# Attention output: TensorE transposes and ScalarE copies replaced by 32x32 block turns on VectorE

**Profiler page.** How to read it: one execution, slowest core, us unless ns; L and a number is a source line. 1 busy time by engine, 2 the same in 40 slices (tenths; PEclk the granted TensorE clock), 3 DMA queues, 4 the chain that set the end, 5 groups by cost and what they waited for, 6 DMA issues and landing times.

```text
span 560.6 us, 7134 instructions
## 1 busy us (share of the span) xinstructions
PE 446.9 (80%) x1968; PEld 279.1 (50%) x1968; DVE 319.6 (57%) x914; ACT 274.0 (49%) x519; POOL 106.7 (19%) x137
## 2 busy tenths in 40 slices
PE   2526867899889589996899489996899599989837
PEld 1223443455465456573466346573466346645524
DVE  5893336338964376459844286469945385445141
ACT  3213334536674376548374176447364476356433
POOL 5422000102512201215221201215121201210210
PEclk9956779798899889999799789999899789969969
DMA  6022505010504204201305104201306031100001
GB/s 232 1 49 64 166 15 116 8 44 2 115 3 141 79 15 101 87 1 35 80 0 165 54 20 95 87 1 40 75 1 191 27 73 42 40 3 2 24 15 37
DMA packets 18610, 32.87 MB, mean 59 GB/s; under 512 B 2416, under 2 KB 8944, under 8 KB 18184
## 3 DMA queue, kind: packets, MB, share of 16 engines
q1 hardware_dynamic: 16736, 27.15, 18.7%
q0 software_dynamic: 1040, 3.67, 2.0%
q10 hardware_dynamic: 816, 1.84, 0.9%
HBM read 7.40 MB, written 4.19 MB: 21 GB/s over the span
## 4 chain that ended last, share of the span: by engine, by line
PE 55%; DVE 15%; DMA 10%; ACT 10%; issue 6%; SPq 3%; POOL 0%; ACTq 0%; DVEq 0%; POOLq 0%
PE ps_w L287 18%; DMA xq<-ct 7%; PE ps_b L351 7%; PE ps_o L384 5%; PE ps_o L387 5%; PE ps_w L422 4%; PE ps_a L372 4%; ACT e L623 3%; DVE nmax L881 3%; SPq L227 2%; PE ps_w L280 2%; PE ps_a L376 2%; PE ps_b L358 2%; PE ps_w L317 2%; DMA aux_sb<-aux 2%
## 5 line engine op out<-in xcount | busy, mean ns | idle before, releaser
L881 DVE TENSOR_REDUCE nmax<-ps_b 128x2 f32<-128x308 f32 x256 | 110.5, 472 | 106.3 <-PE ps_b L351 101.7
L623 ACT ACTIVATE e<-ps_a 128x512 f32<-128x512 f32 x160 | 84.8, 609 | 41.1 <-PE ps_a L372 31.5
L351 PE MATMUL ps_b<-kb,xq 98*128 98x308 f32 x256 | 88.2, 408 | 16.3 <-DVE nmax L881 11.3
L372 PE MATMUL ps_a<-xq,kb 102*128 102x512 f32 x128 | 51.3, 486 | 36.9 <-DMA xq<-ct 27.0
L351 PEld LDWEIGHTS ps_b<-kb,xq 98*128 98x128 f32 x256 | 50.1, 204 | 56.8 <-DVE nmax L881 35.8
L1068 POOL TENSOR_TENSOR nm<-mv,minus_one 128x4 f32<-128x4 f32 x17 | 3.3, 195 | 305.2 <-DVE mv L798 305.2
L372 PEld LDWEIGHTS ps_a<-xq,kb 102*128 102x128 f32 x128 | 24.7, 211 | 53.5 <-issue 21.1
L627 ACT ACTIVATE osb<-ps_o 128x512 f32<-128x512 f32 x32 | 19.1, 598 | 64.0 <-PE ps_o L387 64.0
L384 PE MATMUL ps_o<-e,vr 128*128 128x512 f32 x64 | 40.9, 725 | 0.7 <-ACT e L623 0.7
L287 PE MATMUL ps_w<-w,x1t 128*128 128x256 f32 x128 | 37.5, 446 | 3.0 <-DVE vr L841 2.6
L387 PE MATMUL ps_o<-e,vm 128*32 128x512 f32 x256 | 39.0, 686 | 0.0
(11 more groups left out here) (120 smaller groups left out, 729.5 us busy)
## 6 DMA issues: line engine op xcount, KB each, us to landing
xq<-qh SPq DMA_DIRECT2D x64, 128.0 KB, 2.4
x_in<-x SPq DMA_DIRECT2D x9, 512.0 KB, 3.6
xq<-ql SPq DMA_DIRECT2D x32, 128.0 KB, 2.4
kb<-kb SPq DMA_DIRECT2D x4, 1020.0 KB
out<-rt POOLq DMA_DIRECT2D x7, 512.0 KB, 3.4
kr<-kr SPq DMA_DIRECT2D x4, 408.0 KB
w<-weights ACTq DMA_DIRECT2D x1, 1024.0 KB, 9.7
xq<-ct SPq DMA_DIRECT2D x64, 8.0 KB
```

Source lines behind the costliest of these rows:

```text
L351: pe.matmul(ps_b[:, u % 2, 0:2 * M].rearrange("p (a m) -> p a m", a=2), xq[0:ROW_MAX, par, g, P * j:P * j + P], kb[0:ROW_MAX, par, g, :, 0:M],
L372: done = pe.matmul(ps_a[:, n % 3, :], kb[0:ROWS, par, h // 2, h % 2, 0:M0], xq[0:ROWS, par, h // 2, :], start=True, stop=True)
L623: nc.scalar.activation(e[:, n % 10, :], ps_a[:, n % 3, :], ACT.Exp).then_inc(e_ready, 1)
L881: dve.tensor_reduce(nmax[:, u // 2, 2 * (u % 2):2 * (u % 2) + 2], ps_b[:, u % 2, 0:2 * M].rearrange("p (a m) -> p a m", a=2), AX_X, ALU.ma ...
```

**Timings so far.**

| | before |
|---|---|
| median of 3 runs | 559.44 us (558.48 to 561.49) |
| the profiled execution: its time, its span | 562.25 us, 560.6 us |
| TensorE matmul, busy | 446.9 us (80%), 1968 instructions |
| TensorE weight load, busy (overlaps) | 279.1 us (50%) |
| VectorE, busy | 319.6 us (57%) |
| ScalarE, busy | 274.0 us (49%) |
| chain that ended last | PE 55%, DVE 15%, DMA 10%, ACT 10% |
| mean granted TensorE clock | 0.903 |

**Task.**

```python
q = layernorm(q_heads(layernorm(x) @ Wq.T)) * SCALE
k = layernorm(k_heads(ctx @ Wk.T)); v = v_heads(ctx @ Wv.T)
attn = softmax(q @ k^T)                      # per head, over 154 keys
out = (attn @ v) as (B, N, C)
x = x + out @ Wp.T + bp
xr, xk = mixes of layernorm(x) with the row before it
x = x + sigmoid(xr @ W_r.T) * (relu(xk @ W_k.T)**2 @ W_v.T)
```

**Modification.** VectorE turns `ps_o` in 32x32 blocks into SBUF (`o_rows`), which brings tokens onto the partitions within each block; it divides there, and places two groups side by side in slots of 32 columns. After every second group it turns that back with a second block transpose, straight into `ot`, the layout that the output projection reads. TensorE's two kinds of transposes and ScalarE's two kinds of copies go. The channels of `ot` are now in another order, so the rows of the output weights are loaded in the same order, by eight DMAs from SyncE's queue.

```diff
-        osb = sb("osb", [P, T])
-        rl = sb("rl", [P, J, 4])
-        on = sb("on", [P, J, C])
+        o_rows = sb("o_rows", [P, T // SLOT, SLOT])
+        rl = sb("rl", [P, T // SLOT])
+        on = sb("on", [P, T // SLOT, SLOT])
...
@@ sync, before the rounds
             place_maxima(0, 0, 0)
+            for k in range(4):
+                for o in range(2):
+                    row, source = SLOT * k + D * o, 4 * D * o + D * k
+                    sp.dma_start(w[row:row + D, :, WP, :], weights[source:source + D, :, WP, :]).then_inc(wp_in, 16)
@@ tensor
             def weigh_values(t, par, gr):
...
-                wait(pe, on_ready, GROUPS * t + gr)
+                wait(pe, o_turned, GROUPS * t + gr)
...
-            def values_transposed(t, gr):
-                pe.wait_ge(o_copied, GROUPS * t + gr + 1)
-                for j in range(J):
-                    last = pe.transpose(ps_o[:, P * j:P * j + P], osb[:, P * j:P * j + P], ident)
-                last.then_inc(on_t_ready, 1)
-
-            def o_transposed(t):
-                pe.wait_ge(on_ready, GROUPS * (t + 1))
+            def banks_read(t):
+
                 for hf in range(2):
                     pe.wait_ge(gated, 2 * t + hf + 1)
-                    transpose_tiles(on, hf, ot_ready)
-                    reader[hf] = [(ot_copied, 2 * t + hf + 1)]
+                    reader[hf] = []

             def out_projection(t, hf):
                 free(hf)
-                pe.wait_ge(ot_copied, 2 * (t + 1))
+                pe.wait_ge(ot_ready, KC * (t + 1))
                 project_rows(ot, WP, hf, y_ready)
...
             pe.wait_ge(w_rest_in, 16)
+            pe.wait_ge(wp_in, 16 * 8)
             rounds(pe, one_round)
             last = BLOCKS - 1
-            o_transposed(last)
+            banks_read(last)
@@ scalar
-            def o_copy(t, gr):
-                act.wait_ge(o_ready, GROUPS * t + gr + 1)
-                nc.scalar.activation(osb[:, :], ps_o[:, :], ACT.Copy).then_inc(o_copied, 1)
-
-            def on_copy(t):
-                for hf in range(2):
-                    act.wait_ge(ot_ready, 2 * t + hf + 1)
-                    nc.scalar.activation(ot[:, hf, :], ps_w[:, hf, :], ACT.Copy).then_inc(ot_copied, 1)
...
-            act.dma_start(w[:, :, WV + 1:NW, :], weights[:, :, WV + 1:NW, :]).then_inc(w_rest_in, 16)
+            act.dma_start(w[:, :, FR:NW, :], weights[:, :, FR:NW, :]).then_inc(w_rest_in, 16)
@@ vector
             def divide(t, gr):

-                dve.wait_ge(on_t_ready, GROUPS * t + gr + 1)
-                by_slot = ps_o[:, :].rearrange("p (j k d) -> p j k d", k=4, d=SLOT)
-                dve.reciprocal(rl[:, :, :], by_slot[:, :, :, D]).then_inc(o_steps, 1)
-                dve.wait_ge(o_steps, GROUPS * t + gr + 1)
-                dve.tensor_tensor(on[:, :, 4 * D * gr:4 * D * gr + 4 * D].rearrange("p j (k d) -> p j k d", d=D),
-                                  by_slot[:, :, :, 0:D], rl[:, :, :].unsqueeze(3).broadcast_to([P, J, 4, D]),
-                                  ALU.mult).then_inc(on_ready, 1)
+                m = GROUPS * t + gr
+                dve.wait_ge(o_ready, m + 1)
+                wait(dve, o_steps, 2 * m)
+                dve.transpose(o_rows[:, :, :].rearrange("p n d -> p (n d)"), ps_o[:, :]).then_inc(o_turned, 1)
+                dve.wait_ge(o_turned, m + 1)
+                dve.reciprocal(rl[:, :], o_rows[:, :, D]).then_inc(o_steps, 1)
+                dve.wait_ge(o_steps, 2 * m + 1)
+                dve.tensor_tensor(on[:, :, D * (gr % 2):D * (gr % 2) + D], o_rows[:, :, 0:D],
+                                  rl[:, :].unsqueeze(2).broadcast_to([P, T // SLOT, D]),
+                                  ALU.mult).then_inc(o_steps, 1)
+                if gr % 2 == 1:
+                    wait(dve, y_ready, 2 * t)
+                    dve.wait_ge(o_steps, 2 * m + 2)
+                    dve.transpose(ot[:, gr // 2, :], on[:, :, :].rearrange("p n d -> p (n d)")).then_inc(ot_ready, 1)
```

More of the change, by code:

```diff
@@ L166, in xattn_ffn @@
         max_placed = sems("max_placed0 max_placed1")
[L168 to L172, removed]
+        a_ready, e_ready, o_ready, o_turned, o_steps = sems("a_ready e_ready o_ready o_turned o_steps")
+        wp_in, ot_ready, y_ready, xb_ready, x2_ready = sems("wp_in ot_ready y_ready xb_ready x2_ready")
         mv2_ready, rs2_ready, xn2_ready, x2t_ready, x2t_copied = sems("mv2_ready rs2_ready xn2_ready x2t_ready x2t_copied")
@@ L442, in one_round @@
                 if finish:
-                    o_transposed(t - 1)
+                    banks_read(t - 1)
                 attend(t, par, 0, 3)
@@ L460, in one_round @@
                     x1_transposed(t + 1)
-                values_transposed(t, 0)
                 score_units(t, b, par, 2, 0, 1)
@@ L475, in one_round @@
                     x2_transposed(t - 1)
-                values_transposed(t, 1)
                 score_units(t, b, par, 3, 0, 1)
@@ L493, in one_round @@
                     ffn_gate(t - 1, 0)
-                values_transposed(t, 2)
                 if prepare and par == 1:
@@ L514, in one_round @@
                     maxima_transposed(GROUPS * (t + 1))
-                values_transposed(t, 3)
                 if finish:
@@ L530, in _ @@
             pe.wait_ge(w_rest_in, 16)
+            pe.wait_ge(wp_in, 16 * 8)
             rounds(pe, one_round)
             last = BLOCKS - 1
-            o_transposed(last)
+            banks_read(last)
             for hf in range(2):
-                free(hf)
                 out_projection(last, hf)
@@ L673, in one_round @@
             def one_round(t, b, par, finish, prepare):
-                if finish:
-                    on_copy(t - 1)
                 exponentials(t, 0, 4)
@@ L679, in one_round @@
                     keys_copy(b)
-                o_copy(t, 0)
                 maxima_copy(GROUPS * t + 1)
@@ L692, in one_round @@
                     norm2(t - 1)
-                o_copy(t, 1)
                 maxima_copy(GROUPS * t + 2)
@@ L709, in one_round @@
                     ffn_square(t - 1)
-                o_copy(t, 2)
                 maxima_copy(GROUPS * t + 3)
@@ L724, in one_round @@
                     norm1(t + 2, par)
-                o_copy(t, 3)
                 if prepare:
@@ L742, in _ @@
             last = BLOCKS - 1
-            on_copy(last)
             normalize_rows(1, last, x2, rs2_ready, xn2_ready, J // 2)
```

**Predicted.** It took TensorE to bound the kernel where the change acts: 559.4 - 33.7 (transposes and waiting) + 8 (key copy) + 4 (weight loads) - 2 (end) = 535.7, say 537 us, 8 times in 10 between 522 and 551.

**After the run.** Change in run time: +2.6%.

| | before | changed |
|---|---|---|
| median | 559.96 us of 10 (554.07 to 563.10) | 573.07 us of 10 (569.09 to 576.57) |
| ratio to before, 95% interval | | 1.0257 (1.0209 to 1.0306) |
| profiled execution: span | 560.6 us | 579.6 us |
| TensorE matmul busy, instructions | 446.9 us, 1968 | 439.1 us, 1776 |
| TensorE not busy in the span | 113.7 us | 140.5 us |

The kernel is 2.6% slower, some 13 us. The profiled execution of the changed kernel, at 581.42 us, is longer than the ten timed ones, whose granted clocks were 0.860 to 0.876, so its terms add up to 19 us and not 13.

What follows compares the result with a forecast made beforehand.

Steps and rivals of the forecast that it cites:

- 33.7 us of TensorE work and waiting: Two kinds of transposes leave TensorE's stream: 19.8 us plus 2.4 us waiting for ScalarE's copy, and 9.9 plus 1.6 us.
- TensorE bounds the kernel, so work taken out of its stream is worth nearly its own time.: TensorE, busy 446.9 of 560.6 us, gives back removed work nearly in full wherever no other wait ends at the same place.
- The forecast's sentence on the other side: Longer DMA waits slow twenty-five more groups of eight matmuls (3.18 us, not 1.73): 36 us, near 573 us; slower, chance 0.06.
- Each division ends no later than before, and the turns stay off the path.: VectorE's 48 added turns fit where it idled 1.49 us before each division, 51.2 us over the kernel.
- The size of a turn: Each VectorE block turn taken as an elementwise pass over 128x512 out of PSUM, 0.69 us; 33 us for 48.
- The weight loads cost about 4 us at the start.: At the start TensorE waits for eight output-weight loads, issued one by one at about 0.60 us each: about 4 us.
- Time saved ahead of the key copy is waited out, some 8 us over three rounds.: Even rounds: maxima queue behind the key copy, so about 2.6 us saved before that wait is lost; some 8 us over three.
- The end gains about 2 us.: At the kernel's end the last blocks pass through VectorE alone, gaining about 2 us.

**Why the prediction was wrong.**

Forecast was 537 us, measured 573.07. The main cause: 33.7 us of TensorE work and waiting were counted as gain and were worth nothing, while the two things that the change adds stood on the path: VectorE's turns for about 9 us and the place of the weight loads for about 6. With the weight loads issued earlier the kernel took 567.44 us, with the turns left out as well 558.36, the time before (558.31 beside it).

- **"TensorE bounds the kernel, so work taken out of its stream is worth nearly its own time."** This step failed. TensorE was busy 80% of the span, and its stream was 55% of the chain, but the transposes stood in front of waits that end elsewhere: the maxima queued behind the key copy, VectorE's queries and their low parts. With the loads earlier and no turns TensorE had the transposes less to do, and the time was 0.9986 of before (0.9938 to 1.0033). The other way round, as many transposes that nobody waits for, put back into the changed kernel with the loads earlier, left it at 564.40 us against 567.44, no slower. With them put back, TensorE's time without work was 16.0 us shorter (115.0 against 131.0): the larger part of what was removed had turned into waiting. The term was also too large by itself, since the transposes' records overlap their neighbours': 24.9 us of TensorE's busy time were theirs alone and not 29.7.
- **The clock was put among the ways to be wrong and not into the sum.** The rest of what was removed came back there. The granted clock was 0.895 to 0.915 in the runs of the kernel before, 0.871 to 0.886 in the changed kernel with the loads earlier, 0.894 to 0.906 with the transposes put back; the matmuls common to the last two took 434.8 and 424.9 us. In an odd round of the changed kernel, four matmuls took 3.78 us after a wait for VectorE, where 1.98 stood before: about half the speed, as between the two levels of 1.2 and 2.4 GHz. With the loads earlier the same four took 3.12 us. The Trainium skill, "TensorE: Matmul & The Clock Gate", Part 1, says that "the default state is throttled, and activity releases the throttle"; the runs agree in that the kernel with more TensorE work had the higher clock, as just told. The forecast's sentence on the other side, that DMA waits lengthen and more of the stream runs slowly, named this mechanism and 573 us. That the measured time was just this is luck: its 36 us were all to come from there, and what came, with the longer waits, only cancelled the gain. The turns and the loads, which made the loss, were not in it.
- **"Each division ends no later than before, and the turns stay off the path."** Failed, for about 9 us (6.1 where TensorE keeps as many transposes as before: 564.40 against 558.31). The 51.2 us that VectorE idled stood before 26 of 32 divisions, and an average of them was set against all turns. The second group's division had no idle time before it in five of the eight rounds, among them three of the four odd ones: VectorE works without a gap there, TensorE waits for its end, and the division grew from 0.7 to 2.1 us. TensorE's wait for the low parts of the queries, in front of the feed-forward matmuls, rose from 2.7 to 9.2 us. Moving that division behind the next maxima cut this wait from 9.1 to 1.8 us and raised the wait for the maxima's reduction from 9.1 to 22.4; the time stayed (569.21 us). That later place was no freer.
- **The size of a turn** (0.69 us each, 33 us) was right: 0.71 and 34.2. The Trainium skill, "VectorE: DVE Perf Modes", Rules for kernel authors, calls VectorE the fastest for transposes of 32x32 within a bank. In these traces one turn of 128x512 took 0.71 us, TensorE's four tiles 0.60 us and the copy in front of them 0.60: shorter in sum, but on an engine that TensorE waits for.
- **"The weight loads cost about 4 us at the start."** Right in kind, too small: eight issues took 5.09 us, the last landed 2.21 us after its issue, TensorE waited 8.89 us where no such wait stood before, and loading earlier gave 5.6 us by the medians.
- **"Time saved ahead of the key copy is waited out, some 8 us over three rounds."** This held: the chain's three waits there went from 27.5 us together (8.69, 10.32, 8.50) to 35.4 (11.41, 12.31, 11.67), and to 32.2 with the loads earlier. It should have been asked of every wait and not of one.
- **"The end gains about 2 us."** This held: from the start of the last matmuls that weigh values (523.68 and 544.26 us) to the end of the span it took 36.9 us before and 35.3 after.

Still open is what share of the clock's loss follows from each wait, since no run holds the clock fixed. The amount of TensorE work does not decide it at every place: the feed-forward matmuls of these waits took 33.3 us in the kernel before, 37.3 with the loads earlier, still 37.9 with the transposes put back, and 33.5 with the division moved, where their wait is short. How much each group's turns cost was not separated either.

**What to carry to other kernels.**

A busy share of 80% doesn't make an engine the limit of each stretch. Before work is taken off it, go through the waits that follow each removed instruction and ask whether their releaser comes any sooner; where it doesn't, the removed time turns into waiting, and in a stretch with waits also into a lower clock for the matmuls behind it. A group's busy time overlaps its neighbours' and is the most that can go, not what does. Idle time of the engine that takes the work over counts only where the work will stand, not on average; and a load issued between a result and its consumer on one queue costs its issue time there, so put it into an earlier gap.

**What the runs showed of the hardware.**

- 192 transposes on TensorE that nobody waited for cost no time that could be measured, 567.44 us without and 564.40 with them, since the other matmuls took 9.9 us less and the waits 16.0.
- After a wait of 2.04 us and 0.8 us of matmuls the clock fell to its lower level, and four matmuls behind the next wait (2.13 us) took 3.78 us; in the kernel before, after 1.68 and 1.08 us at the same places, 1.98. The wait alone does not settle it: with the transposes put back, four such matmuls took 1.98 us after a wait of 2.49 us in one odd round and 3.78 after 2.50 in another.
- Faster matmuls on TensorE were no gain where waits followed: with one division of VectorE moved later they took 7.0 us less in the profiled execution, the waits 7.8 us more, and the time stayed (567.44 and 569.21 us).
- A block turn of 128x512 fp32 values took 0.71 us from PSUM (712 ns) and from SBUF (711 ns) alike.
